# The bias of each head's exponential moves from VectorE to GpSimd

## What was changed

The bias is made by GpSimd with the same operation, on one number per row. VectorE's step of a head now ends with the row maximum, which signals a new semaphore; GpSimd waits for it and signals the bias to ScalarE as VectorE did. GpSimd's step has place 0.8 of the head, between the maximum (0.0) and the exponential (0.9), and takes its turn among GpSimd's other steps by that number.

```diff
-HEADS = {"c_sc": -1.95, "c_mx": 0.0, "c_ex": 0.9, "c_tn": 1.9, "c_pv": 6.3}
+HEADS = {"c_sc": -1.95, "c_mx": 0.0, "c_nb": 0.8, "c_ex": 0.9, "c_tn": 1.9, "c_pv": 6.3}
...
+            def bias(h):
+                def step(k):
+                    pool.wait_ge(S["mx"], H * k + h + 1)
+                    pool.tensor_scalar(nb[:, h:h + 1], mx[:, h:h + 1], qsc[:, k % 2, h:h + 1], LN255, ALU.mult,
+                                       ALU.add).then_inc(S["nb"], 1)
+                return step
...
+            for h in range(H):
+                steps["c_nb%d" % h] = bias(h)
             run("pool", steps)
...
                     dve.wait_ge(S["p_s"], m + 1)
-                    link(v.tensor_reduce(mx[:, h:h + 1], SB_[m % 2][:, :], AX.X, ALU.max, negate=True))
-                    v.tensor_scalar(nb[:, h:h + 1], mx[:, h:h + 1], qsc[:, k % 2, h:h + 1], LN255, ALU.mult,
-                                    ALU.add).then_inc(S["nb"], 1)
+                    v.tensor_reduce(mx[:, h:h + 1], SB_[m % 2][:, :], AX.X, ALU.max, negate=True).then_inc(S["mx"], 1)
```

## The program it belongs to

```python
q = _fq_sym(q, axis=-1)
k = _fq_sym(k, axis=-1)
v = _fq_sym(v, axis=2)
attn = jnp.einsum('bhqd,bhkd->bhqk', q, k)
attn = jax.nn.softmax(attn.astype(jnp.float32), axis=-1)
attn = _fq_unsigned(attn, axis=-1)          # whole steps of 1/255 of the row's maximum
out = jnp.einsum('bhqk,bhkd->bhqd', attn, v)
```

## The kernel as it stood

| quantity | value |
|---|---|
| time, median of 3 runs (range) | 757.42 us (755.85 to 757.62) |
| profiled execution: time, span | 756.77 us, 755.0 us |
| TensorE busy | 572.0 us, 76% |
| VectorE busy, instructions | 408.5 us, 54%, 934 |
| ScalarE busy | 277.6 us, 37% |
| GpSimd busy, instructions | 181.3 us, 24%, 286 |
| chain that ended last | TensorE 47%, VectorE 24%, ScalarE 10%, issue 9%, GpSimd 7% |
| row maximum (line 794) in that chain | 7% of the span |
| exponential (line 580) in that chain | 5% of the span |
| mean granted TensorE clock | 0.749 of full speed |

### One profiled run, no edit

The page is one execution under the profiler, slowest core; times in us unless marked ns, Lnnn a source line. Parts: engine busy times, 40 slices in busy tenths (PEclk is TensorE's granted clock), DMA queues, the critical chain, the costliest instruction groups (busy, mean ns, idle before and its releaser), DMA issues.

```text
span 755.0 us, 9228 instructions
## 1 busy us (share of the span) xinstructions
PE 572.0 (76%) x3350; PEld 334.5 (44%) x3350; DVE 408.5 (54%) x934; ACT 277.6 (37%) x479; POOL 181.3 (24%) x286
## 2 busy tenths in 40 slices
PE   5974367847897788989888987898889877867431
PEld 2553234623563465446535644574456334422110
DVE  2185512133445547655774576457655765687613
ACT  1210023013624363445343535443544434356400
POOL 1120207333312023122312250224031402210111
PEclk9965578758875988779777967896789686855555
DMA  9621201001224323423343433234423524458310
GB/s 334 281 52 34 45 10 57 0 15 28 56 53 83 60 56 57 88 56 77 60 83 57 79 73 57 56 78 73 68 57 66 88 56 80 85 100 145 74 24 21
DMA packets 169628, 55.19 MB, mean 73 GB/s; under 512 B 165712, under 2 KB 167152, under 8 KB 168944
## 3 DMA queue, kind: packets, MB, share of 16 engines
q1 hardware_dynamic: 168672, 53.31, 34.1%
q10 hardware_dynamic: 912, 1.30, 0.5%
HBM read 12.64 MB, written 1.05 MB: 18 GB/s over the span
## 4 chain that ended last, share of the span: by engine, by line
PE 47%; DVE 24%; ACT 10%; issue 9%; POOL 7%; DMA 3%; POOLq 0%; SPq 0%; ACTq 0%; DVEq 0%
PE fC L1069 7%; DVE mx L794 7%; PE s L1138 5%; ACT arena_c L580 5%; PE fAB L890 4%; PE fC L1096 4%; PE s L890 3%; PE fAB L1105 3%; PE fC L1072 3%; PE fAB L1022 2%; PE fC L1120 2%; DVE arena_b L763 2%; DVE arena_b L762 2%; PE fC L1087 1%; ACT arena_b L561 1%
## 5 line engine op out<-in xcount | busy, mean ns | idle before, releaser
L580 ACT ACTIVATE arena_c<-s,nb,qsc 128x1024 uint16<-128x1024 f32 x128 | 153.9, 1202 | 203.3 <-DVE nb L795 201.9
L794 DVE TENSOR_REDUCE mx<-s 128x1 f32<-128x1024 f32 x128 | 155.9, 1218 | 20.7 <-PE s L1138 20.5
L1138 PE MATMUL s<-k1t,qiT 64*128 64x512 bf16 x256 | 100.2, 481 | 38.0 <-ACT arena_c L580 37.5
L762 DVE SCALAR_TENSOR_TENSOR arena_b<-arena_b,fC 128x256 f32<-128x256 f32 (+1 forms) x48 | 19.1, 398 | 114.7 <-ACT arena_b L561 114.4
L1069 PE MATMUL fC<-w,xT 128*128 128x512 f32 (+1 forms) x96 | 68.0, 853 | 2.3 <-DVE arena_b L763 1.6
L411 POOL TENSOR_SCALAR e<-e,ehi 128x1024 f32<-128x1024 f32 x32 | 36.1, 1129 | 119.8 <-ACT e L549 119.3
L1154 PEld LDWEIGHTS ob<-v1i,arena_c 128*128 128x128 f16 x1024 | 41.1, 101 | 53.2 <-issue 44.4
L1072 PE MATMUL fC<-b,arena_b 128*128 128x256 f32 (+1 forms) x192 | 54.9, 415 | 4.9 <-DVE arena_b L763 4.9
L1072 PEld LDWEIGHTS fC<-b,arena_b 128*128 128x128 f32 x192 | 40.4, 224 | 33.5 <-issue 19.1
L976 PE MATMUL fAB<-qbd,k0all 32*128 32x256 f32 x256 | 41.2, 442 | 15.7 <-ACT e L549 15.6
L1154 PE MATMUL ob<-v1i,arena_c 128*128 128x16 f16 x1024 | 46.6, 173 | 3.1 <-DMA arena_c<-arena_c 3.1
(11 more groups left out here) (204 smaller groups left out, 895.4 us busy)
## 6 DMA issues: line engine op xcount, KB each, us to landing
arena_c<-arena_c SPq DMA_TRANSPOSE x128, 3.1
w<-in_w SPq DMA_DIRECT2D x1, 1408.0 KB, 15.7
w2a<-in_w2a SPq DMA_DIRECT2D x1, 1152.0 KB, 18.8
arena_c<-in_ctxt SPq DMA_DIRECT2D x2, 512.0 KB, 6.1
arena_d<-in_wg SPq DMA_DIRECT2D x1, 1024.0 KB, 20.2
arena_d<-in_wu SPq DMA_DIRECT2D x1, 1024.0 KB, 20.6
arena_d<-in_wd SPq DMA_DIRECT2D x1, 1024.0 KB, 4.9
out_y<-xs SPq DMA_DIRECT2D x8, 128.0 KB, 2.0
```

The source lines that it names most:

```text
L580: act.activation(nq[:, n % NQ, :], SB_[n % 2][:, :], ACT.Exp, scale=qsc[:, k % 2, h:h + 1], bias=nb[:, h:h + 1], accum_out=s255[:, k % 2, ...
L762: link(v.scalar_tensor_tensor(gs[:, 0:w], th[:, 0:w], 1.0, fC[:, 0:w], ALU.add, ALU.mult))
L794: link(v.tensor_reduce(mx[:, h:h + 1], SB_[m % 2][:, :], AX.X, ALU.max, negate=True))
L1138: i = mm(SB_[m % 2][:, c * 512:(c + 1) * 512], qiT[lo:lo + 64, k % 2, h // 2, :], k1t[lo:lo + 64, h // 2, c * 512:(c + 1) * 512], start=Tr ...
```

## On the chip

Change in run time: +2.1%.

The changed kernel takes 773.21 us (median of 4 runs, 772.67 to 773.83) against 757.52 us before. The ratio is 1.021, with a 95% interval of 1.0189 to 1.0231: 15.7 us slower. The profiled execution took 773.76 us, with a span of 772.0 us at a mean granted TensorE clock of 0.753 (before: 755.0 us at 0.749).

What follows compares the result with a forecast made beforehand. No single engine was taken to bound the second attention: mostly TensorE's order of steps, in places one head's round. The terms -5 + 3 + 4 = +2 us gave 759.0 us, range 751 to 767.

Steps and rivals of the forecast that it cites:

- the extra crossing between engines: Way from VectorE over GpSimd to ScalarE: 0.15 us more per head, on the chain's 31 heads 3 us likely, 4 to 5 at most.
- head 10's place in GpSimd's order: Head 10's bias must stand behind two normalizations, so its exponential begins 1.7 us later; 4 us lost in all.
- a gain of 5 us on VectorE: Where VectorE carries the chain, as around head 10: two places per tile at 0.3 us each, about 5 us in 8 tiles.
- I take 0.5 us per tile as lost, 4 us in all: Most of head 10's 1.7 us delay falls into TensorE's other work; 0.5 us per tile is lost, 4 us in all.
- At the other heads GpSimd's long steps end before the maximum does: At heads other than head 10, GpSimd's long steps end before the row maximum; the sum holds no queue cost for them.

## Review

### Why the prediction was wrong

The forecast was 759.0 us, a loss of 2 us. Measured were 773.2 us, a loss of 15.7 us. It had two costs, 3 us for the extra crossing between engines and 4 us for head 10's place in GpSimd's order, against a gain of 5 us on VectorE. The signs of the costs were right, but head 10's was far too small; delays at other heads were denied; and the gain did not come.

**The main cause: head 10's bias queues behind other work of GpSimd.** With only this one head's bias made by GpSimd, the kernel took 771.1 us against 757.4 us, 13.7 us more. In the trace of the full change, the stretch from head 9's to head 13's exponential is 11.5 us longer over the eight tiles; the whole span is 17.0 us longer. The forecast saw this queue: the bias would stand behind two normalizations, the exponential would begin 1.7 us later, and most of that would fall into TensorE's other work. Its step "I take 0.5 us per tile as lost, 4 us in all" failed. In the first two tiles, where two normalizations stand ahead of the bias, the stretch lost 0.6 and 0.5 us, as forecast. In four tiles a third one stood ahead too: the bias waited 3.29 us instead of 1.75 us, TensorE idled 2.11 us behind it, and the stretch lost 2.2 us. The seventh tile, with one normalization ahead and a wait of 1.32 us, lost 1.8 us. Head 10 isn't the whole loss: with only its bias put back on VectorE this stretch was as short as before the change (124.1 us in all, before 126.1 us), and the kernel still took 767.3 us, 9.9 us more than before.

**The order was read off rounded numbers.** The bias and the third normalization have the same place, 22.8 of a turn, written as different sums. The description of the change, and the prediction with it, put the bias first throughout; in four tiles rounding puts it second. Moving the bias ahead of the second normalization, on the same engine, brought the stretch in those tiles from 19.4 to 17.1 or 17.2 us. Moving it just ahead of the third brought it to 17.85 us. So the order makes the loss in this stretch, and not the operation.

**"At the other heads GpSimd's long steps end before the maximum does" failed as well.** With this step the forecast put the other heads' delay at nothing. Head 6's maximum ended at 350.47 us in the third tile, but a GpSimd step of the expert stage, which itself waited for ScalarE, ended only at 352.31 us:

```profile
351.59 0.72 POOL L435 TENSOR_TENSOR arena_b<-arena_b 128x256 f32<-128x256 f32 x1 [0.69 <-ACT arena_b L577]
...
352.41 0.26 POOL L475 TENSOR_SCALAR nb<-mx,qsc 128x1 f32<-128x1 f32 x1
```

The bias waited 1.94 us, and so in seven of the eight tiles. The exponential of this head lost far less by it: it started 1.99 us after its maximum before the change already, held up on ScalarE, and 2.35 us after it now. Head 11's bias, behind the third normalization, waited 0.6 to 1.4 us.

**Head 0's bias collided with VectorE.** VectorE's multiplication of two operands in SBUF began 0.18 us before the bias, and the bias took 1.16 us instead of 0.26 us in six tiles. When that multiplication was made to wait for the bias, the bias took 0.26 us everywhere, and the seam behind the third tile (from head 13's exponential to head 0's of the next tile) fell from 12.20 to 11.30 us at the same granted clock (11.19 us before the change, at a clock of 0.96 instead of 0.92). The Trainium skill, page "SBUF — State Buffer", section "Who interferes with whom", says that a VectorE instruction with two SBUF inputs contends with a GpSimd instruction that reads SBUF. In the same section the Trainium skill calls contention between the two an exclusive lock and says that the order of issue decides who blocks. The trace agrees: the multiplication, which came first, ends at 397.66 us and the bias at 397.79 us. One of the seven seams grew by 1.06 us beside a fast bias, at a lower granted clock (0.69, before 0.75).

**The crossing was about right per head, and its sum may have been too small.** The forecast had 0.15 us more per head for the way over GpSimd, 3 us in all as likely and 4 to 5 us at most; undisturbed heads show 0.39 us from the maximum's end to the exponential instead of 0.28 us, 0.11 us more. With heads 0 and 10 put back on VectorE and 14 left on GpSimd the kernel took 763.3 us against 756.3 us, 7.0 us more (ratio 1.0050 to 1.0107). The waits at heads 6 and 11 are in that too, and part of it may be the clock, 0.744 to 0.752 in those runs against 0.747 to 0.754 beside them.

**VectorE's gain of 5 us did not come.** The forecast had VectorE carry the chain of waits around head 10, so that its next addition, started earlier, would shorten it. In the second tile that addition did start 1.13 us after the start of head 10's maximum instead of 1.68 us. But the chain there ran through GpSimd's normalizations before the change already (from 366.35 to 370.37 us in the third tile), and this addition is not on it. With head 10's bias on GpSimd but ahead of the second normalization, where it waited only 0.22 us, the stretch of tiles 2 to 5 was 17.1 or 17.2 us, against 17.2 us before the change: at most 0.1 us per tile gained. Over the kernel VectorE is 27.1 us less busy and waits 12.2 us longer for scores.

**What stays open.** Repairs of single places did not sum up in the total. With head 10's bias ahead of the second normalization its stretch was 9.4 us shorter in all, yet the kernel took 771.8 us, only 1.4 us less than the 773.2 us of the changed kernel. With the bias just ahead of the third normalization the stretch was 6.6 us shorter, yet it took 782.3 us. With VectorE's multiplication held back the seams were 6.5 us shorter, yet it took 775.9 us. In all three the same matmuls ran at a lower granted clock in other stretches and kept TensorE busy longer there; with the multiplication held back the last tile's first heads also took 1.5 us longer at an unchanged clock. Why the clock falls with one order and not with another is not shown. So 11.5 us is what head 10's queue added to its own stretch, and not what mending it alone gave back.

### What to carry to other kernels

An engine with little to do is not an engine without a queue: before a small link of a chain is moved to it, look at what stands just ahead of it in that engine's order, in every repetition, and break ties between places by hand. Price the slowest repetition rather than the undisturbed one: most heads paid 0.1 us each for this move, while head 10 waited up to 3.3 us and head 0's bias took 0.9 us longer. And read a repair by its own stretch as well as by the total, since the granted clock can move the total by as much.

### What the runs showed of the hardware

A GpSimd operation on one number per row took 1.16 us instead of 0.26 us when VectorE had begun a 1.21 us multiplication of two SBUF operands 0.18 us earlier, and 0.26 us in all 128 cases when the two were kept apart. VectorE's multiplication kept its 1.21 us beside it, so only the later of the two paid in these six cases.

The same 51 matmuls of a seam kept TensorE busy for 8.26 us at a mean granted clock of 0.92, for 10.35 us at 0.75 and for 11.91 us at 0.70. In the third tile they ran at 0.92 after a stretch in which TensorE was busy for 74% of the time (14.41 of 19.38 us), and at 0.70 to 0.87 after stretches with 81 to 82%; but the kernel before had 0.96 in that seam after 83% (14.32 of 17.19 us), so the share of that one stretch does not decide it.
